# A mixture-of-experts middle stage: indirect transfers paced by tiles, work inside the tile loop reordered, and the tiles' results stored from ScalarE's queue

## What was changed

- The 14 last scatter pairs each wait for a count of finished tiles; before they stood at steps of the gating. The 16 gather pairs of group 0 wait likewise for tiles of group 1, two tiles a pair, and the small powers of layer two stand at other places among them.
- `store_pair` moves from SyncE's stream to ScalarE's, one tile later than the pair is complete; SyncE only loads quads, each as soon as its buffer is free.
- Transposing and splitting of the next quad (`slot_T`, `slot_halves`) come one tile earlier.
- The output part of the experts (`MOE_AT`) begins at tile 8 of group 1, not 14, and ends at tile 30, not 34; the statistics and normalizing of sequences 0 to 2 for layer three move into the tile loop.
- TensorE's filler matmuls: 30 for 22 at the start, 9 more in the first step of stage 0, and 5 fewer ahead of each rank in the late gating steps.

```diff
-                      28: ((3, 2), (3, 3)), 30: ((4, 0),), 31: ((4, 1),), 32: ((4, 2), (4, 3)),
-                      34: ((5, 0), (5, 1)), 36: ((5, 2), (5, 3)), 38: ((6, 0), (6, 1)), 39: ((6, 2), (6, 3)),
-                      42: ((7, 0), (7, 1)), 43: ((7, 2), (7, 3))}
+                      28: ((3, 2), (3, 3)), 30: ((4, 0),), 31: ((4, 1),)}
+        SCATTER_TILE = ((4, 2, 0), (4, 3, 2), (5, 0, 5), (5, 1, 9), (5, 2, 11), (5, 3, 13), (6, 0, 15), (6, 1, 17),
+                        (6, 2, 19), (6, 3, 21), (7, 0, 23), (7, 1, 25), (7, 2, 27), (7, 3, 29))
-        MOE_AT = (14, 16, 18, 20, 22, 24, 26, 28, 30, 32, 33, 34)
+        MOE_AT = (8, 10, 12, 14, 16, 18, 20, 22, 24, 26, 28, 30)
 # SyncE
-            def store_pair(g, j, many):
-                r = ring(g, j)
-                sp.wait_ge(g_made, GFIRST[g] + j + many)
-                sp.dma_start(g_rows[g][...], slot_g[:, r % 8:r % 8 + many]).then_inc(slot_stored[r // 2 % 4], 16)
             for n, (g, q) in enumerate(QUADS):
-                for j in quad_tiles(g, q):
-                    if j % 2 == 1 or j == GTILES[g] - 1:
-                        store_pair(g, j - j % 2, 1 + j % 2)
-                    if j == min(4 * q + 2, GTILES[g] - 1) and n + AHEAD < len(QUADS):
-                        if QUADS[n + AHEAD] == (1, 0):
-                            rows_ready(1)
-                        load_quad(n + AHEAD)
+                if n + AHEAD < len(QUADS):
+                    if QUADS[n + AHEAD] == (1, 0):
+                        rows_ready(1)
+                    load_quad(n + AHEAD)
 # GpSimd
-            for step in range(NT, GATE_END):
-                gate(step, 0)
-                gate(step, 1)
-            for t in range(2 * CH + 3):
+            power(1, SEQS - 2)
+            for i, c, tile in SCATTER_TILE:
+                pool.wait_ge(g_made, tile + 1)
+                scatter(i, c)
+                if (i, c) == (4, 3):
+                    res_power(1, SEQS - 1)
+                if (i, c) == (5, 0):
+                    power(1, SEQS - 1)
+            for t in range(4 * CH):
+                pool.wait_ge(g_made, GTILES[0] + 2 * t + 2)
                 gather(t)
-            res_power(2, 0)
-            gather(3 * CH - 1)
-            gather(3 * CH)
-            power(2, 0)
-            gather(3 * CH + 1)
-            gather(3 * CH + 2)
-            gather(3 * CH + 3)
-            res_power(2, 1)
+                if t == 9:
+                    res_power(2, 0)
+                if t == 12:
+                    power(2, 0)
+                if t == 14:
+                    res_power(2, 1)
             power(2, 1)
             res_power(2, 2)
 # ScalarE
+            def store_pair(g, j, many):
+                r = ring(g, j)
+                act.wait_ge(g_made, GFIRST[g] + j + many)
+                act.dma_start(g_rows[g][...], slot_g[:, r % 8:r % 8 + many]).then_inc(slot_stored[r // 2 % 4], 16)
                     slot_tanh(GFIRST[g] + j)
-                    if j % 4 == 1 and n + 1 < len(QUADS):
+                    if j % 2 == 0 and j > 0:
+                        store_pair(g, j - 2, 2)
+                    if j == GTILES[g] - 1:
+                        store_pair(g, j - j % 2, 1 + j % 2)
+                    if j % 4 == 0 and n + 1 < len(QUADS):
                         slot_halves(n + 1)
-                    if g == 1 and j == 34:
+                    if g == 1 and j == 30:
                         z(2, 0)
 # VectorE
-                    if g == 1 and j in (26, 34):
-                        rbn_stats(2, (j - 26) // 8)
-                    if g == 1 and j in (27, 35):
-                        rbn_aggr(2, (j - 27) // 8)
-                    if g == 1 and j in (30, 37):
-                        x_add(2, (j - 30) // 7)
-                    if g == 1 and j == 31:
-                        bn_stats(2, 0)
-                    if g == 1 and j == 32:
-                        bn_aggr(2, 0)
-                    if g == 1 and j == 33:
+                    if g == 1 and j in (20, 28, 36):
+                        rbn_stats(2, (j - 20) // 8)
+                    if g == 1 and j in (21, 29, 37):
+                        rbn_aggr(2, (j - 21) // 8)
+                    if g == 1 and j in (24, 33):
+                        x_add(2, (j - 24) // 9)
+                    if g == 1 and j in (25, 34):
+                        bn_stats(2, (j - 25) // 9)
+                    if g == 1 and j in (26, 35):
+                        bn_aggr(2, (j - 26) // 9)
+                    if g == 1 and j == 29:
                         scales(2, 0)
             lo(2, 0, ZT_lo[0][:], ZT_hi[0][:])
-            bn_stats(2, 1)
-            residB_tile(3 * CH - 1)
-            bn_aggr(2, 1)
-            rstats(2, 2)
 # TensorE
-                        for k in range(5):
-                            pe.matmul(bank(2)[:, 3 * P:4 * P], ident[:], ident[:], start=True, stop=True)
+                        if step < NT:
+                            for k in range(5):
+                                pe.matmul(bank(2)[:, 3 * P:4 * P], ident[:], ident[:], start=True, stop=True)
-            keep_busy(22, 6)
+            keep_busy(30, 6)
                 pe.matmul(bank(i % 2), centre, w1[:, i, :], start=True, stop=False)
+                if i == 0:
+                    keep_busy(9, 6)
-                    if j % 4 == 1 and n + 1 < len(QUADS):
+                    if j % 4 == 0 and n + 1 < len(QUADS):
                         slot_T(n + 1)
```

More of the change, by code:

```diff
@@ L473, in load_quad @@
                       .then_inc(slot_loaded[n % AHEAD], 16)
-            def store_pair(g, j, many):
-                r = ring(g, j)
-                sp.wait_ge(g_made, GFIRST[g] + j + many)
-                sp.dma_start(g_rows[g][j * P:(j + many) * P, :].rearrange("(k p) d -> p k d", p=P),
-                             slot_g[:, r % 8:r % 8 + many]).then_inc(slot_stored[r // 2 % 4], 16)
             rows_ready(0)
@@ L1015, in weights_exp @@
                 act.activation(below[:, gseqs(g)], below[:, gseqs(g)], ACT.Exp).then_inc(gate_a, 1)
+            def store_pair(g, j, many):
+                r = ring(g, j)
+                act.wait_ge(g_made, GFIRST[g] + j + many)
+                act.dma_start(g_rows[g][j * P:(j + many) * P, :].rearrange("(k p) d -> p k d", p=P),
+                              slot_g[:, r % 8:r % 8 + many]).then_inc(slot_stored[r // 2 % 4], 16)
             slot_halves(0)
@@ L1722, in _ @@
                             gate(NT + j // 2 - 1, 1)
-                        elif j > 2:
-                            gate(NT + j // 2 - 1, 2)
                     if j == 3:
@@ L1732, in _ @@
                         slot_rest(n + 1)
+                    if g == 0 and 2 < j and j % 2 == 1 and NT + j // 2 - 1 < GATE_END:
+                        gate(NT + j // 2 - 1, 2)
                     if g == 1 and j in MOE_AT:
```

## The program it belongs to

```python
x = x + _layernorm(_L0_attn_ref(_layernorm(x), ...))      # state-space layer
x = x + _layernorm(_L0_ffn_ref(_layernorm(x), ...))       # mixture of experts: the stage of the change
x = x + _layernorm(_L1_attn_ref(_layernorm(x), ...))      # grouped attention
x = x + _layernorm(_L1_ffn_ref(_layernorm(x), ...))       # gated feed-forward

def _L0_ffn_ref(x, Wg, W1, b1, Wo, bo):
    gate_scores = softmax(einsum('btd,ed->bte', x, Wg))
    topk_val, topk_idx = top_k(gate_scores, 2)
    comb = (one_hot(topk_idx, E) * (topk_val / (topk_val.sum() + EPS))[..., None]).sum(axis=-2)
    for e in range(E):                                    # E = 8, H = 256
        h = einsum('btd,hd->bth', x, W1[e]) + b1[e]
        a, b = split(h, 2)
        out = out + (einsum('bth,dh->btd', a * sigmoid(b), Wo) + bo) * comb[..., e:e + 1]
```

## The kernel as it stood

| | |
|---|---|
| median of 3 timed runs | 586.03 us |
| the three runs | 588.98, 586.03, 564.69 us |
| the profiled execution, its own time | 562.23 us |
| its span on the core | 560.5 us |
| mean granted TensorE clock | 0.974 of full |
| TensorE matmul, weight load | 477.9 us (85%), 393.2 us (70%) |
| VectorE, ScalarE, GpSimd | 454.2 us (81%), 309.0 us (55%), 309.9 us (55%) |
| chain that ended last | PE 32%, POOL 23%, issue 20%, DVE 15%, DMA 4%, ACT 3% |
| the 78 tiles | about 246 to 355 us of the span |

### One profiled run, no edit

How to read it: one execution, slowest core, us unless ns; L and a number is a source line. 1 busy time by engine, 2 the same in 40 slices (tenths; PEclk the granted TensorE clock), 3 DMA queues, 4 the chain that set the end, 5 groups by cost and what they waited for, 6 DMA issues and landing times.

```text
span 560.5 us, 10952 instructions
## 1 busy us (share of the span) xinstructions
PE 477.9 (85%) x3068; PEld 393.2 (70%) x3085; DVE 454.2 (81%) x1742; ACT 309.0 (55%) x655; POOL 309.9 (55%) x349
## 2 busy tenths in 40 slices
PE   6899898899988988677987897789999998889990
PEld 2555786687876766555765685678888988778890
DVE  4586669999898989978774687798999898799974
ACT  3676777578565655224554564564555665455530
POOL 5862364544666777675750678477876322234332
PEclk9799999999999999999998998799999999999996
DMA  7702999920001000134636995122221000001011
GB/s 201 235 4 74 287 286 285 287 74 2 22 15 33 16 25 24 40 117 134 201 119 199 285 274 164 48 69 60 62 67 49 2 2 1 1 1 34 24 39 56
DMA packets 74213, 54.87 MB, mean 98 GB/s; under 512 B 5665, under 2 KB 69665, under 8 KB 74154
## 3 DMA queue, kind: packets, MB, share of 16 engines
q1 hardware_dynamic: 69034, 41.58, 25.1%
q0 software_dynamic: 5120, 12.59, 7.7%
HBM read 19.70 MB, written 34.45 MB: 97 GB/s over the span
## 4 chain that ended last, share of the span: by engine, by line
PE 32%; POOL 23%; issue 20%; DVE 15%; DMA 4%; ACT 3%; SPq 1%; POOLq 0%; DVEq 0%; ACTq 0%
POOL z_rows L554 9%; POOL shared_buf L567 5%; PE ps L1902 3%; PE ps L1904 3%; PE ps L1903 3%; DMA g_rows<-slot_g 3%; POOL tails L702 2%; POOL rstds L539 2%; PE ps L2296 2%; PE ps L2362 2%; POOL work L677 2%; DVE X L1203 2%; PE ps L2121 1%; PE ps L2387 1%; PE ps L2364 1%
## 5 line engine op out<-in xcount | busy, mean ns | idle before, releaser
L567 POOL DMA_INDIRECT shared_buf<-g_rows,back x64 | 62.9, 983 | 35.1 <-issue 16.5
L554 POOL DMA_INDIRECT z_rows<-Z,dest x64 | 64.4, 1006 | 17.3 <-issue 16.7
L816 ACT ACTIVATE Z<-X,shift,rstds 128x128 f32<-128x128 f32 x128 | 53.3, 483 | 14.6 <-DVE shift L1167 10.9
L539 POOL TENSOR_TENSOR rstds<-vars_t,mhalf 128x4 f32<-128x4 f32 (+1 forms) x24 | 31.5, 1311 | 45.0 <-DVE vars_t L1190 25.0
L1902 PE MATMUL ps<-w_hi,ZT_hi 128*128 (+1 forms) x110 | 46.1, 419 | 10.4 <-DVE ZT_lo L1624 8.4
L1002 ACT ACTIVATE half_tanh<-ps 128x256 f32<-128x256 f32 x78 | 29.4, 382 | 40.3 <-PE ps L1904 37.9
L1686 DVE SCALAR_TENSOR_TENSOR slot_g<-half_tanh,ps 128x256 f32<-128x256 f32 x78 | 31.4, 417 | 20.8 <-DMA g_rows<-slot_g 11.2
L544 POOL TENSOR_TENSOR res_rstd<-rvar,mhalf 128x4 f32<-128x4 f32 x24 | 25.2, 1050 | 37.6 <-DVE rvar L1258 37.6
L2121 PE MATMUL ps<-dtx,Edec 128*128 128x64 f32 x256 | 33.8, 275 | 8.1 <-DVE tails L1646 7.0
L1903 PE MATMUL ps<-w_lo,ZT_hi 128*128 (+1 forms) x110 | 40.6, 369 | 0.0
L1904 PE MATMUL ps<-w_hi,ZT_lo 128*128 (+1 forms) x110 | 40.6, 369 | 0.0
(11 more groups left out here) (359 smaller groups left out, 1573.7 us busy)
## 6 DMA issues: line engine op xcount, KB each, us to landing
z_rows<-zero SPq DMA_DIRECT2D x34, 512.0 KB, 6.7
g_rows<-slot_g SPq DMA_DIRECT2D x38, 256.0 KB, 2.3
slot_zs<-z_rows SPq DMA_DIRECT2D x78, 64.0 KB
X<-in_x SPq DMA_DIRECT2D x4, 512.0 KB, 6.4
RES<-in_W1T SPq DMA_DIRECT2D x4, 512.0 KB, 5.2
out<-X SPq DMA_DIRECT2D x7, 256.0 KB, 2.3
z_rows<-Z,dest POOLq DMA_INDIRECT x64, 2.3
shared_buf<-g_rows,back POOLq DMA_INDIRECT x64, 3.3
```

Of the source, the lines that this page charges most:

```text
L539: pool.tensor_tensor(rstds[:, 0:k], vars_t[:, 0:k], mhalf[:, 0:k], ALU.pow).then_inc(zpow_made, 1)
L554: pool.indirect_dma_start(z_rows[group(i)], bass.IndirectOffsetOnAxis(ap=dest[:, i, k, c:c + 1], axis=0), Zr[i % 4][:, c], None).then_inc( ...
L567: pool.indirect_dma_start(got[:, c, k], None, g_rows[group(i)], bass.IndirectOffsetOnAxis(ap=back[:, i, k, c:c + 1], axis=0))\
L816: act.activation(dst[:, c], X[:, i, c], ACT.Identity, bias=bias[:, c:c + 1], scale=rstd[:, c:c + 1]).then_inc(z_made, 1)
```

## On the chip

The edit cost 0.81% of the run time.

| | before | after |
|---|---|---|
| median of the timed runs | 569.75 us (42 runs) | 568.68 us (42 runs) |
| ratio after to before, 95% interval | | 1.0081 (1.0059 to 1.0104) |
| profiled execution, its span | 562.23, 560.5 us | 566.33, 564.6 us |
| mean granted TensorE clock | 0.974 | 0.960 |

The changed kernel is 0.8% slower, about 4.6 us. The medians look equal only because 14 of the 42 runs of the kernel before took over 584 us, while none of the 99 runs of the kernels in this document that have the added filler matmuls at the start, the changed kernel among them, took over 577.2; the ratio leaves such runs out.

A forecast was written before the change was run, and what follows sets the result against it. TensorE's split matmuls were taken to pace the 78 tiles until SyncE's stream blocks. About 4 us around 300, 4 before 355 and 2 by the clock sum to 10: profiled 562.2 becomes about 552; predicted 555 us, between 545 and 579.

The forecast's parts named there:

- SyncE waits for the last scatters of group 1, 25.2 us at the longest: In the tile stage, SyncE's stream blocks on those scatters for 25.2 us, with stores of group 0 queued behind.
- take back about 4 us of the 5.2 idle around 300: TensorE's idle time in 290 to 300 and 310 to 320 us: stores on ScalarE recover about 4 of 5.2 us.
- The gain of 10 us: Whole kernel: the sum of the predicted gains, taking the profiled 562.2 us to about 552.
- gathers start some 12 us earlier: GpSimd's gathers: with stores on ScalarE they start some 12 us earlier and are then paced by the tiles.
- take back about 4 of the 6.9 us before 355: TensorE's idle in 340 to 355 us: earlier gathers and normalizing in the loop recover about 4 of 6.9 us.
- 2 us by the clock: If the clock stays up, 16.4 us of matmul at 0.84 lose up to 2.6 us; 2 counted as gain.
- the fillers at the start count as nothing: Start of the kernel: the added filler matmuls were counted as nothing in the sum.
- the stores' issues are off the path: ScalarE: 40 new issues of 0.425 us, 17 us over 109 us, off the path since ScalarE is partly idle.
- The rival named for the other side: Around 310 to 320 us, earlier gathers collide with transfers and ScalarE delays tanh: about 566 us; chance 0.31 for within 2%.

## Review

### Why the prediction was wrong

**The main cause.** The change is 0.8% slower (1.0081, 1.0059 to 1.0104), because group 0, on which the gathers and layer three wait, ends later. Two of its reorderings, made alone in the kernel before, are enough for most of that: 1.0064 (1.0034 to 1.0093). In the one, the gathers wait for tiles while VectorE combines gathered rows six tiles earlier. The other isn't in the list of the change, and the shortened diff leaves its lines out: VectorE's expert picks of the gating now stand behind the tile's product and the quad's splitting, beside the five fewer filler matmuls on TensorE ahead of each late rank.
```diff
 # VectorE
-                        elif j > 2:
-                            gate(NT + j // 2 - 1, 2)
...
+                    if g == 0 and 2 < j and j % 2 == 1 and NT + j // 2 - 1 < GATE_END:
+                        gate(NT + j // 2 - 1, 2)
```
The traces put the loss mainly on the gating: the loss in the stage of the tiles, 5.2 us, is there in full when group 1 begins (5.9 us at its second tile). Put back alone in the changed kernel the gating's order gave 1.0035, the gathers' 1.0038, both together 1.0030 (0.9986 to 1.0075); none of the three is by itself clear of noise against 1.0081. With the gating back, putting the gathers back too gained nothing, so the second order's share isn't shown. Nor is it shown whether the late picks or the missing fillers matter, and whether 0.3% is left for another part. The trace with both put back is 3.9 us longer than before, of which 1.6 us lie behind layer three's last `at`, in code that no edit touches: the granted clock was 0.50 there in 498 to 501 us, and 1.00 before.

**How the picks cost.** TensorE runs in order and needs `pickb` for the ranks; it waited 7.1 us for it in three pieces, 0.7 us before, and its clock fell to 0.68 of full in 260 to 270 us. Tile 28 came 44.4 us after the first product, 40.7 before. In the four traces with another single part of the change put back it came at 43.8 to 47.4, in the kernel before with the two reorderings alone at 46.5, and in both traces with the gating put back at 40.4. Ranks come later, so destinations, so the last scatter of group 1: 48.0 us after the first tile's product, 43.4 before. Group 1's tiles can't be loaded until that scatter has landed, and TensorE has their transposes in its stream between the tiles 36 and 38 of group 0. So the late scatter also holds up the end of group 0: tile 38 came at 59.1 us, 54.2 before, and after it the first gather, at 64.3 and 60.5 us, and layer three, at 121.5 and 116.3. With the picks and the late fillers put back alone the wait was gone, the last scatter at 46.0 us, tile 38 at 57.1, the first gather at 61.8 and layer three at 117.9. Taking the tile waits off the scatters while the picks stayed late didn't help: 1.0131 (1.0055 to 1.0207), last scatter at 49.7 us. What keeps 46.0 above 43.4 wasn't tested; the pacing of the scatters is one candidate. Nor was a kernel tried in which TensorE does group 1's first transposes behind group 0's last tile.

**What the gathers' order did.** VectorE now combines six tiles earlier and waited 6.6 us for gathered rows to land, 3.5 us at once, where before it waited for none; in its in-order stream the products of the tiles stood behind that. Tiles 40 to 70 took 41.5 us, 36.3 before and 34.1 with this part put back. The seven last tiles, which no longer share VectorE with the output part, gave most of it back: tiles 40 to 77 took 51.0 us, 51.4 before and 49.3 with the part put back. Layer three doesn't wait for the tiles alone but for the gathers, and GpSimd issues the 32 of group 0 one behind the other: from first to last start they took 43.8 us, 43.7 before. From the first gather to layer three's first `at` it was 57.2 us, 56.7 with this part put back and 55.9 before; in nine traces it lies between 54.8 and 57.3, and the kernel before with both reorderings has the 54.8. So in the stage this order shows no clear cost. In layer three first to last `at` took 109.8 us, 108.5 before and 108.6 with it put back.

**Step "SyncE waits for the last scatters of group 1, 25.2 us at the longest": misread.** The 25.2 us are SyncE's wait for group 0's scatters, before the first tile, and the changed kernel has them too. The wait that stood ahead of group 0's stores was 6.4 us.

**Step "take back about 4 us of the 5.2 idle around 300": this failed.** The prediction held that freeing the stores from SyncE's wait for scatters would let the tiles run on. The freeing happened: VectorE's 11.2 us of waiting for buffers went to nothing, and tiles 28 to 36 took 6.8 us where they had taken 10.6. That is the predicted 4 us, but it didn't last: tiles 36 to 38 took 8.0 us instead of 2.9. The wait behind it is the same event. The stores were held because the last scatters hadn't landed, and those scatters also hold group 1's rows, for whose transposes TensorE waited 4.3 us ahead of tile 37; whatever group 0 gains it waits out at the border. With gating and gathers put back and the stores still on ScalarE, tile 36 ran 3.1 us ahead of before, counted from the first product, and TensorE then waited 6.8 us for the load. The stores' move alone gave 0.998 (0.9939 to 1.0022), the change without it 1.0083 against 1.0081. The gain of 10 us had no such source.

**Step "gathers start some 12 us earlier": this failed.** The tile view has all gathers of group 0, before and then after (the last two numbers are first and last start):
```profile
L567 POOL DMA_INDIRECT shared_buf<-g_rows,back x32: 942/946/1199, 306.8 to 350.5; - x32
```
```profile
L557 POOL DMA_INDIRECT shared_buf<-g_rows,back x32: 942/948/1202, 308.3 to 352.1; - x32
```
They began at 306.8 before and at 308.3 after: 1.5 us later. The 12 us seem to come from the chain that ended last, in which the first gather stands at 318.5 us; a chain shows only the pieces that it passes through. And 12 us weren't to be had: in both kernels the first gather waits until every pair of group 0 is stored, and the last product of group 0 began at 300.6 us before and at 303.1 after.

**Step "take back about 4 of the 6.9 us before 355", and 2 us by the clock: failed.** The last product moved from 354.1 to 357.2 us. TensorE's idle time in 340 to 355 fell to 3.4 us but came back behind it: in 340 to 372 it idled 8.1 us, 7.6 before. The clock rose from 0.84 to 1.00 in 340 to 355 but was 0.80 in 355 to 372.

**Terms that the sum left out.** It priced neither the later picks and the missing late fillers nor the earlier combining; the first is where the loss begins.

**Step "the fillers at the start count as nothing": in the change's favour, its size not shown.** The granted clock in 12 to 30 us rose from 0.81 to 1.00, and the first product of a tile came 2.3 us sooner. Windows of before, then after:
```profile
12.00:30.00 18.00, 15.87 (x66) 9.33 (x66) 10.22 (x54) 12.29 (x27) 14.52 (x24) 0.81 0.68 213
```
```profile
12.00:30.00 18.00, 17.58 (x92) 10.09 (x90) 13.65 (x65) 13.89 (x31) 15.55 (x27) 1.00 0.67 206
```
In all eight traces with these fillers the clock was 1.00 there, in the three without 0.81, 0.91 and 0.54. The 2.3 us are one execution against one: with the fillers the first product came between 244.0 and 253.6 us, latest in two executions whose clock fell to 0.73 in 30 to 45 us; without them it came at 246.3, 248.0 and 270.8. No run tested the fillers by themselves.

**Right: the stores' issues are off the path.** They took 0.367 us each on ScalarE, and the stores' queue made no difference. The Trainium skill says the same on its page "DMA: Bandwidth & Descriptors", section "Issuing engines are not separate DMA queues": transfers started by different engines share the same 16 DMA engines, and spreading them saves only the issuing time. The runs agree: 1.0083 with the stores on SyncE, 1.0081 on ScalarE.

**The rival named for the other side** (earlier gathers collide with loads and stores, ScalarE delays the tanh, 566 us) had the profiled time, 566.3 us, by luck, but not the mechanism. VectorE's wait for the tanh did grow from 9.2 to 22.4 us, but with the stores put back it fell to 12.9 us and the time stayed at 1.0083. DMA was no fuller: 0.96 at 294 GB/s in 310 to 320 us, against 0.97 at 299. That the median of 568.7 us lies inside 545 to 579 is luck as well: the range was wide for the spread of the runs, and the change moved the time the other way than the sum.

### What to carry to other kernels

When a wait holds two things, ask what else hangs on the same event before you count its release as gain: freeing the stores helped nothing, since the next tiles needed the same scatters, and TensorE had them in its stream ahead of group 0's last ones. Before a wait is priced, place it in time: the longest one of a list may belong to another stage. In an in-order stream work moved earlier is paid where its input is late, so place a consumer by when its data land; and look for the first and last instance of an operation in the view of its tile, as a chain of waits leaves out those that it doesn't pass through.

### What the runs showed of the hardware

- A hole of a few us on TensorE cost twice here. After its 4.05 us wait up to 266.87 us the next tile's three matmuls took 0.77, 0.63 and 0.63 us; at 273.79 us, with the clock back, they took 0.48, 0.40 and 0.39 us. The granted clock was 0.50 in 264 to 270 us, the lower of the two levels 1.2 and 2.4 GHz; in the kernel before, without such a hole, it was 1.00 in the same stretch.
- From issue to landing a gather of 128 KB took 2.7/3.8/6.2 us (min/median/max) in the changed kernel, 2.7/4.0/4.9 before. The median hardly moved; one late landing of 6.2 us in a stream without slack was enough for VectorE's longest wait, 3.5 us.
